# Both gating layers of a fused attention and expert kernel multiply split operands

**Profiler page.** How to read it: one execution, slowest core, us unless ns; L and a number is a source line. 1 busy time by engine, 2 the same in 40 slices (tenths; PEclk the granted TensorE clock), 3 DMA queues, 4 the chain that set the end, 5 groups by cost and what they waited for, 6 DMA issues and landing times.

```text
span 1936.2 us, 35930 instructions
## 1 busy us (share of the span) xinstructions
PE 1894.2 (98%) x12384; PEld 1690.3 (87%) x12384; DVE 1043.5 (54%) x2262; ACT 829.4 (43%) x1661; POOL 932.9 (48%) x667
## 2 busy tenths in 40 slices
PE   7999999999999999999999999999999999999996
PEld 5888888888888887687778787999999999999996
DVE  7777777777777776666677768422121212212121
ACT  6666666666666664633544434211111111212111
POOL 4666666666666563045566666672222222222222
PEclk9999999999999999999999999999999999999998
DMA  6211111111111102121111110478777787787774
GB/s 222 66 37 37 33 36 33 36 36 36 50 33 36 36 31 86 55 71 31 29 44 45 44 33 1 153 245 273 238 272 255 255 274 253 260 267 239 259 251 138
DMA packets 104279, 233.83 MB, mean 121 GB/s; under 512 B 20676, under 2 KB 84891, under 8 KB 96032
## 3 DMA queue, kind: packets, MB, share of 16 engines
q1 hardware_dynamic: 79648, 220.48, 32.3%
q0 software_dynamic: 24576, 12.69, 4.4%
HBM read 194.56 MB, written 78.45 MB: 141 GB/s over the span
## 4 chain that ended last, share of the span: by engine, by line
PE 58%; DVE 1%; ACT 0%; issue 0%; POOLq 0%; POOL 0%; ACTq 0%; DVEq 0%
PE bank L1860 32%; PE bank L82 19%; PE bank L1147 4%; PE bank L2032 1%; PE bank L1995 1%; PE bank L1643 1%; DVE early L1522 0%; DVE b_h_low L1425 0%; ACT b_h_high L1322 0%; POOLq L2067 0%; ACT early L1328 0%; DVE b_s2T_low L1425 0%; DVE b_g L1509 0%; DVE b_g L1511 0%; ACT b_hT L1305 0%
## 5 line engine op out<-in xcount | busy, mean ns | idle before, releaser
L1955 DVE TENSOR_TENSOR c_gT<-bank,c_sil 128x480 f32<-128x480 f32 x128 | 84.1, 657 | 534.2 <-PE bank L1860 529.7
L1837 POOL DMA_INDIRECT slots<-b_row,b_index x224 | 249.4, 1114 | 202.1 <-issue 115.8
L1972 POOL DMA_INDIRECT out_rows<-c_y,c_x x96 | 134.2, 1398 | 345.2 <-DMA out_rows<-c_y,c_x 188.3
L1860 PE MATMUL bank<-c_gT,c_w 128*128 128x160 f32 x1536 | 221.8, 301 | 0.0
L1860 PE MATMUL bank<-c_xT,early 128*128 128x160 f32 x1536 | 219.1, 299 | 0.6 <-ACT c_xT L1925 0.6
L1860 PE MATMUL bank<-c_xT,c_w 128*128 128x160 f32 x1536 | 219.2, 299 | 0.0
L1860 PEld LDWEIGHTS bank<-c_xT,early 128*128 128x128 f32 x1536 | 211.3, 190 | 0.7 <-issue 0.7
L1860 PEld LDWEIGHTS bank<-c_xT,c_w 128*128 128x128 f32 x1536 | 211.3, 190 | 0.0
L1860 PEld LDWEIGHTS bank<-c_gT,c_w 128*128 128x128 f32 x1536 | 210.5, 190 | 0.0
L1932 ACT ACTIVATE c_sil<-bank 128x480 f32<-128x480 f32 x128 | 73.0, 570 | 273.9 <-PE bank L1860 273.9
L439 POOL TENSOR_TENSOR last_row<-last_row,a_e 128x256 f32<-128x256 f32 x33 | 54.4, 1648 | 130.8 <-DVE a_e L694 129.1
(11 more groups left out here) (317 smaller groups left out, 4944.4 us busy)
## 6 DMA issues: line engine op xcount, KB each, us to landing
c_w<-in_e2T SPq DMA_DIRECT2D x64, 768.0 KB, 4.5
c_w<-in_e1T SPq DMA_DIRECT2D x32, 1536.0 KB
early<-in_e1T SPq DMA_DIRECT2D x31, 1536.0 KB
slots<-a_fill SPq DMA_DIRECT2D x16, 642.0 KB
c_x<-slots SPq DMA_DIRECT2D x48, 200.6 KB, 2.8
a_x_in<-in_x SPq DMA_DIRECT2D x32, 128.0 KB, 2.0
xT_tiles<-a_xT SPq DMA_DIRECT2D x32, 128.0 KB
swaT_tiles<-a_swaT SPq DMA_DIRECT2D x32, 128.0 KB, 1.7
```

The source lines that it names most:

```text
L1837: pool.indirect_dma_start(out=T["slots"], out_offset=bass.IndirectOffsetOnAxis(ap=index[:, t, k:k + 1], axis=0), in_=row[:, t, :], in_offs ...
L1860: return nc.tensor.matmul(out, lhsT, rhs, start=first, stop=last, skip_group_check=True)
L1955: dve.tensor_tensor(flat(gT[p][:, g * H:(g + 1) * H, :]), psum[2 + 2 * g][:, 0:H * CAP], flat(sil[:, g * H:(g + 1) * H, :]), ALU.mult).the ...
L1972: pool.indirect_dma_start(out=T["out"], out_offset=bass.IndirectOffsetOnAxis(ap=token, axis=0), in_=y[q % 2][:, h, :], in_offset=None, bou ...
```

**Timings so far.**

| what | value |
|---|---|
| median of 3 runs | 1938.38 us (1937.74 to 1939.63) |
| the profiled execution | 1937.96 us, span 1936.2 us |
| PE busy | 1894.2 us, 98% of the span |
| VectorE busy (DVE) | 1043.5 us, 54% |
| ScalarE busy (ACT) | 829.4 us, 43% |
| stage 2 begins | at about 763 us of the span |
| mean granted clock of TensorE | 0.99 of full speed |
| idle of PE in stage 2, longest piece | 3.2 us, before the first chunk's merged rows are turned |

**Reference program.**

```python
out_mem = _mlp(*upd, k_flat).reshape(x_in.shape)
g1 = jax.nn.sigmoid(out_swa @ lin1.T)
g2 = jax.nn.sigmoid(out_mem @ lin2.T)
out_merged = g1 * out_swa + g2 * out_mem
...
x = x + ga * out_merged
h = _layernorm(x, axis=-1) * (1 + cb) + sb
x = x + gb * _L0_ffn_ref(h, ...)     # shared layer and 64 experts
```

**Modification.** linT is held as a high and a low part, split once at the start of stage 2; it is loaded into x2 first. The attention rows are split into the buffers of hT's parts, the memory rows (om) into those of xT's parts. The matmuls of both layers become `mm_split`. Because buffers are shared, the split of the next chunk's x moves behind the memory layer, swaT is loaded again as soon as L1507 has read it, and several waits are added or changed. The diff, cut only in its repeated headers:

```diff
--- before.py
+++ after.py
@@ -1094,7 +1094,7 @@
         return sb(name + "_high", shape, F32R), sb(name + "_low", shape, F32R)
 
     w1T, w2T, mod, ident, b1c, b2c = (buf[k] for k in ("w1T", "w2T", "mod", "ident", "b1c", "b2c"))
-    linT = sb("linT", [P, 2, DC, D])
+    linT = split("linT", [P, 2, DC, D])
     wgT = sb("wgT", [P, DC, E])
     s1T = split("s1T", [P, DC, 2 * FFN])
     s2T = split("s2T", [P, FC, D])
@@ -1156,8 +1156,13 @@
 
         return a[:, :, k * P:(k + 1) * P]
 
+    def by_chunk(a):
+        return flat(a[:]).rearrange("p (t n) -> p t n", t=TPC)
+
     def by_tile(a):
         return a.rearrange("p (t n) -> p t n", t=TPC)
+
+    oms, swaTs, lin_raw = xTs, hTs, flat(x2[:])
 
     gT, sil, gTs = hidden, [hidden[:, FC + p, :] for p in range(2)], h2
 
@@ -1198,7 +1203,7 @@
 
         def load_swaT(c):
 
-            wait_past(sp, S("parts"), c)
+            wait_past(sp, S("swaT_used"), c)
             sp.dma_start(swaT[:], swaT_tiles[:, tiles(c), :]).then_inc(S("swaT_in"), 16)
 
         def load(c):
@@ -1209,22 +1214,22 @@
             sp.wait_ge(S("base"), 2 * c)
             sp.dma_start(out_rows[:, tiles(c - 1), :], base[:]).then_inc(S("base_out"), 16)
 
+        sp.dma_start(lin_raw, T["linT"].rearrange("p a k n -> p (a k n)")).then_inc(S("lin_in"), 16)
+        load_swaT(0)
         for cols, raw in s1_raw:
             sp.dma_start(raw, T["s1T"].rearrange("p k n -> p (k n)")[:, cols]).then_inc(S("s1_in"), 16)
-        load_swaT(0)
-        sp.dma_start(linT[:], T["linT"]).then_inc(S("lin_in"), 16)
         sp.dma_start(wgT[:], T["wgT"]).then_inc(S("wg_in"), 16)
         load(0)
         load_xT(1)
 
         sp.wait_ge(S("h2_low"), 4)
         sp.dma_start(s2_raw, T["s2T"].rearrange("p k n -> p (k n)")).then_inc(S("s2_in"), 16)
+        load_swaT(1)
         load_xT(2)
-        load_swaT(1)
         load(1)
         with sp.Fori(1, CHUNKS - 2) as c:
+            load_swaT(c + 1)
             load_xT(c + 2)
-            load_swaT(c + 1)
             store(c)
             load(c + 1)
         load_swaT(CHUNKS - 1)
@@ -1308,6 +1313,7 @@
         def late(c):
 
             act.wait_ge(S("hT"), 2 * c)
+            wait_past(act, S("lin_mm"), min(4 * c + 2, 4 * CHUNKS) if isinstance(c, int) else 4 * c + 2)
             act.copy(flat(hTs[0][:]), flat(hT[:])).then_inc(S("hT_high"), 1)
             act.wait_ge(S("lg"), c)
             act.activation(gate[:], lg[:], ACT.Exp).then_inc(S("gate_exp"), 1)
@@ -1337,10 +1343,21 @@
         def x_high(c):
             act.wait_ge(S("xT_in"), 16 * c)
             wait_past(act, S("z_mm"), c * HC)
+            wait_past(act, S("lin_mm"), c * 4)
             act.copy(xTs[0][:], xT[:]).then_inc(S("xT_high"), 1)
+
+        def swa_high(c):
+            act.wait_ge(S("swaT_in"), 16 * (c + 1))
+            wait_past(act, S("sh_mm"), c * 2 * FC - 2 * FC)
+            act.copy(flat(swaTs[0][:]), flat(swaT[:])).then_inc(S("swa_high"), 1)
 
         def body(c, after, more, p=None):
             for j in range(HC + 1):
+                if not after and j == 2:
+                    act.wait_ge(S("lin_in"), 16)
+                    act.copy(flat(linT[0][:]), lin_raw).then_inc(S("lin_high"), 1)
+                if not after and j == 4:
+                    swa_high(c)
                 if j < HC:
                     act.wait_ge(S("z_mm"), c * HC + j + 1)
 
@@ -1358,11 +1375,13 @@
                 act.wait_ge(S("s1_in"), 16 * len(s1_raw))
                 for cols, raw in s1_raw:
                     act.copy(s1_flat[0][:, cols], raw).then_inc(S("s1_high"), 1)
-            if more:
-                x_high(c + 1)
             if after:
                 copy_rows(c, hm, row[p], p)
             for g, (dst, banks) in enumerate(((g1, (5, 6)), (g2, (7, 0)))):
+                if g == 1:
+                    for m in range(DC):
+                        act.wait_ge(S("om"), 2 * c + m + 1)
+                        act.copy(block_of(oms[0], m), block_of(om, m)).then_inc(S("om_high"), 1)
                 for m in range(DC):
                     act.wait_ge(S("lin_mm"), c * 4 + 2 * g + m + 1)
 
@@ -1372,8 +1391,12 @@
                         wait_past(act, S("base_out"), (c - 1) * 16)
                     act.activation(block_of(dst, m), by_tile(bank(banks[m])), ACT.Sigmoid)\
                        .then_inc(S("gated"), 1)
+            if more:
+                x_high(c + 1)
             if after and more:
                 late_shared(c, BANK_SH)
+            if more:
+                swa_high(c + 1)
 
         body(0, False, True)
         act.wait_ge(S("s2_in"), 16)
@@ -1501,10 +1524,14 @@
                 wait_past(dve, S(f"row_out{p}"), sent(c, p))
             dve.tensor_scalar(index[:], slot8[:], -1.0, float(E * CAP), ALU.mult, ALU.add).then_inc(S("index"), 1)
 
+        def swa_low(c):
+            dve.wait_ge(S("swa_high"), c + 1)
+            low(flat(swaTs[1][:]), flat(swaT[:]), flat(swaTs[0][:])).then_inc(S("swa_low"), 1)
+
         def merge(c):
 
             dve.wait_ge(S("gated"), 4 * c + 2)
-            dve.tensor_tensor(g1[:], g1[:], swaT[:], ALU.mult)
+            dve.tensor_tensor(g1[:], g1[:], swaT[:], ALU.mult).then_inc(S("swaT_used"), 1)
             dve.wait_ge(S("gated"), 4 * c + 4)
             dve.tensor_tensor(g2[:], g2[:], om[:], ALU.mult).then_inc(S("parts"), 1)
             dve.wait_ge(S("parts"), c + 1)
@@ -1528,10 +1555,12 @@
                     gT_low(c, j - 1)
             gT_low(c, FC - 1)
 
-        def base_rows(c, merges, x2, base=base):
+        def base_rows(c, merges, x2, base=base, between=None):
 
             dve.wait_ge(S("merged"), merges)
             for g in range(2):
+                if g == 1 and between:
+                    between()
                 dve.wait_ge(S("so_mm"), 2 * c - 1 + g)
 
                 if not isinstance(c, int) or c < CHUNKS:
@@ -1578,6 +1607,10 @@
             dve.tensor_tensor(hm[:], hm[:], rows_of(mod[:, 3, :]), ALU.add).then_inc(S("hm"), 1)
 
         def body(c, after, more, p=None):
+            if not after:
+                dve.wait_ge(S("lin_high"), 1)
+                low(flat(linT[1][:]), lin_raw, flat(linT[0][:])).then_inc(S("lin_low"), 1)
+                swa_low(c)
             h2_low(c)
             if after:
                 scores(c, 2)
@@ -1587,13 +1620,15 @@
                 for i, (cols, raw) in enumerate(s1_raw):
                     dve.wait_ge(S("s1_high"), i + 1)
                     low(s1_flat[1][:, cols], raw, s1_flat[0][:, cols]).then_inc(S("s1_low"), 1)
-                x_low(c + 1)
             for m in range(DC):
                 dve.wait_ge(S("om_mm"), 2 * c + m + 1)
 
                 wait_past(dve, S("parts"), c)
                 dve.tensor_scalar(block_of(om, m), by_tile(bank(3 + m)), b2c[:, m:m + 1], None, ALU.add)\
                    .then_inc(S("om"), 1)
+                dve.wait_ge(S("om"), 2 * c + m + 1)
+                dve.wait_ge(S("om_high"), 2 * c + m + 1)
+                low(block_of(oms[1], m), block_of(om, m), block_of(oms[0], m)).then_inc(S("om_low"), 1)
             if after:
                 slots_of(c, index[p], p)
             if after and more:
@@ -1603,9 +1638,11 @@
                 dve.wait_ge(S("s2_high"), 1)
                 low(flat(s2T[1][:]), s2_raw, flat(s2T[0][:])).then_inc(S("s2_low"), 1)
             if more:
+                x_low(c + 1)
                 if after:
-                    x_low(c + 1)
-                    base_rows(c, c + 1, x2)
+                    base_rows(c, c + 1, x2, between=lambda: swa_low(c + 1))
+                else:
+                    swa_low(c + 1)
                 residual(c, x2, hm, False)
             else:
                 for j in (0, 1):
@@ -1701,7 +1738,7 @@
             if i == 0:
                 routed(c)
             if i == 1:
-                pe.wait_ge(S("om"), 2 * c + 2)
+                pe.wait_ge(S("om_low"), 2 * c + 2)
             if i in (3, 4, 5, 6):
                 pe.wait_ge(S("gated"), 4 * c + i - 2)
             if i == 7:
@@ -1735,7 +1772,8 @@
 
         def gate_of_attention(c, m):
             for k in range(DC):
-                ins = mm(bank(5 + m), linT[:, 0, k, m * P:(m + 1) * P], block_of(swaT, k), k == 0, k == DC - 1)
+                ins = mm_split(nc, bank(5 + m), cut(linT, slice(None), 0, k, slice(m * P, (m + 1) * P)),
+                               [block_of(by_chunk(a), k) for a in swaTs], k == 0, k == DC - 1)
             ins.then_inc(S("lin_mm"), 1)
 
         def body(c, after, last=False):
@@ -1754,8 +1792,8 @@
                                    [block_of(a, k) for a in xTs], k == 0, k == DC - 1)
                 ins.then_inc(S("z_mm"), 1)
             if not after:
-                pe.wait_ge(S("lin_in"), 16)
-            pe.wait_ge(S("swaT_in"), 16 * (c + 1))
+                pe.wait_ge(S("lin_low"), 1)
+            pe.wait_ge(S("swa_low"), c + 1)
             pe.wait_ge(S("h2"), c * HC + 6)
             gate_of_attention(c, 0)
             if after:
@@ -1776,9 +1814,10 @@
```

(5 more changed lines are left out.)

**Effect.** New time over old: 1.0019, so close to no change.

The changed kernel takes 1941.29 us (median of 37 runs, 1939.00 to 1945.62) against 1938.14 us before (median of 37 runs beside it, 1934.95 to 1940.44): 3.15 us more, ratio 1.0019 with a 95% interval from 1.0013 to 1.0024 (it is taken over the single runs; the two medians alone give 1.0016). The profiled execution took 1942.56 us, its span 1940.8 us.

A forecast was written before the change was run, and what follows sets the result against it. The prediction took TensorE to bound the token stage. Middle chunks -3.0, last merge +0.7, first chunk's end +3.9 and low clock +1.0 summed to +2.6 us: 1941.0 us, range 1937.0 to 1945.0 us.

The forecast's parts named there:

- Removed work on TensorE: Token stage: three split passes take 0.69 us where a float32 product takes 0.86 us; 11 us less over eight chunks.
- The attention half keeps its gain: Attention products in each chunk: the 0.69 us saved should stay, as their split is made under the shared layer.
- The memory half nets nothing or loses 0.1 us: Memory products in each chunk: TensorE waits about 0.7 us for the second block of rows, cancelling the 0.69 us saved.
- Chunks 1 to 6 bring 3 us: Middle chunks of the token stage: each gains about 0.5 us, 3 us in all.
- The first chunk's end costs 3.9 us: End of first chunk: the later load of attention rows delays chunk 1 from 799.97 to near 803.9 us.
- The low clock after the idle time costs 1 us more: Start of chunk 1: perhaps 1 us more lost, as the granted clock is low after TensorE has idled.
- The last merge costs 0.7 us: Last chunk: the merge is led by VectorE, which is 1.4 us later; 0.7 us lost, net.

**Why the prediction was right, and which terms were off.**

The forecast was 1941.0 us, 2.6 us more than before, with a range from 1937.0 to 1945.0 us; the changed kernel took 1941.29 us. The parts that were named are the parts that moved: a small gain in the middle chunks, a loss at the end of the first and at the end of the last. That the sum came within 0.3 us is partly luck, because the sizes of its terms were further off than that.

The main cause of the measured 3.15 us more is one order of two copies on ScalarE at the end of the first chunk, on top of gains that mostly did not arrive. There ScalarE copied the next attention rows, which it had to wait for (3.85 us of load, begun only when VectorE had read the old rows), ahead of its copy of the shared layer's second weights; VectorE's low parts and then TensorE's chunk 1 stood behind it. With the two copies swapped and nothing else, the kernel took 1937.92 us against 1941.29 us, no longer different from before (ratio 0.9996, 0.9987 to 1.0005). The cost was 2.7 us in the trace and 3.4 us in the medians. The other large part is the wait in the memory half: with one block of the shared layer moved under it, and the copies left as they were, the kernel took 1936.79 us, 4.5 us less.

Point by point:

- **Removed work on TensorE.** The prediction read 0.229 us for a pass over 512 columns and 0.43 us for each of the two instructions of a float32 product, so 0.17 us saved for each of 64 products, 11 us. Right: the passes take 0.23 us in the new trace, and where nothing waits the saving shows. With the memory layer's wait covered by a block of the shared layer, the period from chunk to chunk fell from 58.82 to 57.65 us, 1.17 of the 1.38 us removed. The Trainium skill, page "TensorE: Matmul & The Clock Gate", section "Back-to-back issue gap", gives columns divided by 2.4 GHz plus 2.5 ns as the gap of isolated matmuls at the full clock, about 216 ns at 512 columns, and about 131 ns for a stream of weight loads and matmuls. The stream here shows 229 ns, 6% above the first figure and far above the second, and the measurement decides.
- **The attention half keeps its gain.** Nearly: it brings 0.51 us in the chunk shown, 0.48 in the mean of five, and not 0.69. With that half alone the kernel took 1933.87 us, 4.6 us less than before. Most of the missing part is a wait of the transposes for the normalised rows, 1.03 us for eight of them and not 0.87: TensorE comes sooner, and VectorE later, because it makes the low part of the attention rows first (1.23 us, with 0.37 us idle ahead of it until ScalarE has made the high part).
- **The memory half nets nothing or loses 0.1 us.** The mechanism was right: 0.76, 0.63 and 0.70 us follow each other on VectorE, ScalarE and VectorE, and TensorE has work for 1.6 us. The size was off. It loses 0.29 us a chunk, by the period of 59.11 us when it is changed alone (58.82 before). The idle time is 0.66 us, as forecast; but the wait costs more than its idle time. From the start of the last pass ahead of it to the first behind it are 1.06 us, where passes in a row start 0.23 us apart: 0.83 us lost. The first pass behind it is followed after 0.33 us and not 0.23: 0.1 us more. Set against the 0.69 us saved, these two make a loss of 0.24 of the 0.29 us. The rows are below.
- **Chunks 1 to 6 bring 3 us.** This is the term that was furthest off. Each brings 0.2 us (period 58.61), 1.3 us in six chunks, because both halves above were rated too well. By the forecast's own terms (0.69 us kept, nothing to 0.1 lost) it should have been 0.6 to 0.7 us a chunk; it took 0.5 and did not say why. The two halves add up: -0.51 and +0.29 alone, -0.21 together.
- **The first chunk's end costs 3.9 us.** Measured 3.76 us from chunk 0's first product to chunk 1's, in the chain that was forecast: load 3.85 us, copies of 1.05 and 1.38 us, then 1.6 and 1.2 us on VectorE. (The start of chunk 1 before the change, 799.97 us, does not stand in the rows that the forecast names for it; it is in the chain of waits of that trace.) For such a load the Trainium skill, page "DMA: Bandwidth & Descriptors", section "Anatomy of one DMA — SWDGE (gpsimd) path", has a fit for the other kind of queue, a fixed part of about 2.0 us and the rest at 436 GB/s. Worked out from that page, 512 KB would take an estimated 3.2 us. The trace has 3.85 us, and the measurement decides.
- **The low clock after the idle time costs 1 us more.** It cost about 1.4 us more: before, chunk 1's first 48 passes took 12.38 us, 1.37 more than in later chunks; after, its first 54 took 15.14 us, 2.75 more. By the end of the chunk the difference was 1.02 us, with the chunk's own gain in it. The kind of the loss was right. Its size is partly luck: the low clock comes after idle time in all these kernels, in the one before too, and the length of the last idle time does not order the losses. With the attention half alone TensorE had idled 0.78 us ahead of chunk 1, and the first 54 passes took 15.45 us. The table below has what does order them.
- **The last merge costs 0.7 us.** From chunk 6 to the experts it is 0.33 us more. In the trace VectorE leads from the last om to the merge, as forecast.

In sum, stage 2 lost 3.93 us in the profiled executions where 2.6 us were forecast: the gain of the middle chunks was rated 1.7 us too high and the loss at the last merge 0.4 us too high. The medians differ by 3.15 us, and where the two measures part by some 0.8 us was not traced.

The wait in the memory half, by the timeline of TensorE in the changed kernel (start us, us; a pass's length overlaps the next, so starts are compared):

```profile
1070.30 0.39 PE L82 MATMUL bank<-pair_low,b_linT_high 128*128 128x512 f32 x1
1070.53 0.40 PE L82 MATMUL bank<-pair_high,b_linT_low 128*128 128x512 f32 x1
1071.59 0.50 PE L82 MATMUL bank<-pair_high,b_linT_high 128*128 128x512 f32 x1 [0.66 <-DVE pair_low L1448]
1071.92 0.40 PE L82 MATMUL bank<-pair_low,b_linT_high 128*128 128x512 f32 x1
```

The rows that show the clock, by windows (us, busy of PE, PEld, DVE, ACT and POOL, granted clock, DMA share, GB/s): those in which it falls and comes back, and one between. The kernel before, whose chunk 1 begins at 799.97 us:

```profile
798.50:799.00 0.50, 0.50 (x6) 0.50 (x5) 0.50 (x1) 0.00 (x0) 0.00 (x0) 0.63 0.61 199
800.00:804.00 4.00, 4.00 (x13) 3.25 (x14) 3.78 (x11) 1.35 (x2) 0.00 (x0) 0.74 0.16 33
802.00:802.50 0.50, 0.50 (x4) 0.41 (x3) 0.47 (x2) 0.00 (x0) 0.00 (x0) 0.95 0.00 0
```

The changed kernel, chunk 1 from 804.47 us:

```profile
799.50:800.00 0.50, 0.50 (x5) 0.23 (x2) 0.00 (x0) 0.50 (x2) 0.00 (x0) 0.64 0.00 0
804.40:808.40 4.00, 3.93 (x9) 3.15 (x10) 3.93 (x6) 0.94 (x1) 0.00 (x0) 0.50 0.42 131
809.50:810.00 0.50, 0.50 (x3) 0.40 (x2) 0.46 (x5) 0.03 (x1) 0.00 (x0) 0.62 0.86 295
```

The kernel with the attention half alone, chunk 1 from 799.88 us:

```profile
799.00:799.50 0.50, 0.10 (x1) 0.00 (x0) 0.50 (x1) 0.00 (x0) 0.00 (x0) 0.61 0.00 0
799.80:803.80 4.00, 3.92 (x9) 3.15 (x10) 3.93 (x6) 0.94 (x1) 0.00 (x0) 0.50 0.00 0
805.50:806.00 0.50, 0.50 (x3) 0.36 (x2) 0.42 (x3) 0.50 (x2) 0.00 (x0) 0.57 1.08 385
```

A granted clock of 0.50 is 1.2 GHz, half the full 2.4 GHz; at it passes start 0.43 us apart and not 0.23. A window with a share between 0.50 and 1 is one in which the clock changed, so the share gives the moment. That yields, for all six kernels (one trace each):

| kernel | last idle time before chunk 1, us | clock low in chunk 1 for, us | its first passes longer than later ones by, us |
|---|---|---|---|
| before | 0.36 | 2.1 | 1.37 |
| changed | 4.35 | 5.4 | 2.75 |
| two copies swapped | 1.80 | 5.5 | 2.80 |
| attention half alone | 0.78 | 6.1 | 3.06 |
| memory half alone | 0.93 | 3.9 | 2.03 |
| a block of the shared layer moved | 4.12 | 5.3 | 2.70 |

The loss is half of the time that the clock stayed low in chunk 1, within 0.1 us in five kernels and 0.3 us in the one before. Nearly half of the changed kernel's low stretch lay in the pause itself (from about 799.6 to 804.5 us), where it cost next to nothing. So the kernel before lost less because its clock came back 2.1 us into the chunk. What sets that moment is open.

**What to carry to other kernels.**

When a pass of the bottleneck is made cheaper by preparing its operand on other engines, the gain arrives only where the preparation has cover: read the last step's length from the row of the same operation, and set it against the work that the bottleneck has between the two. Price the wait by the starts of the passes around it: it cost 0.9 us where the idle time was 0.66 us. Here 2.3 us stood against 1.6 us, and one block of other work in between brought the gain back.

ScalarE worked through its list in order here: the copy that waited for a load held up the one behind it, and swapping the two was worth 3.4 us. A copy that waits for a load must not stand ahead of one that someone needs at once. The boundary between the first chunk and the loop is a good place to look, because the order there can be changed without touching the loop.

**What the runs showed of the hardware.**

- A float32 product over 512 columns took two instructions of 0.43 us each, 0.86 us; the same product in three float32r passes took 0.69 us.
- Around a wait on a semaphore in which TensorE is recorded idle for 0.66 us, the starts of the two passes lay 1.06 us apart, and the pass after it started 0.33 us ahead of its follower, where passes in a row are 0.23 us apart.
- After a pause at the end of chunk 0 the first 48 or 54 passes lost between 1.4 and 3.1 us to the low clock (12.38 us for 48 against 11.01 in later chunks; 15.45 us for 54 against 12.39). The loss was about half of the time that the clock was still low behind chunk 1's first product (2.1 to 6.1 us), and the length of the last idle time, 0.4 to 4.4 us, did not order it.
